# Kernel change: sums of the first two pairs moved to VectorE, small products regrouped behind P5 and P7

**Trace summary.** The page is one execution under the profiler, slowest core; times in us unless marked ns, Lnnn a source line. Parts: engine busy times, 40 slices in busy tenths (PEclk is TensorE's granted clock), DMA queues, the critical chain, the costliest instruction groups (busy, mean ns, idle before and its releaser), DMA issues.

```text
span 1539.1 us, 31987 instructions
## 1 busy us (share of the span) xinstructions
PE 1526.1 (99%) x9049; PEld 1274.3 (83%) x9049; DVE 959.8 (62%) x1424; ACT 690.2 (45%) x1391; POOL 593.1 (39%) x587
## 2 busy tenths in 40 slices
PE   9899999999999999999999999999999999999998
PEld 7688888888888888888888888888888888888887
DVE  7966666566666566665666655666656666566654
ACT  5544444444444444444444444444444444444443
POOL 5534434333443244343333432444424434333440
PEclk9999999999999999999999999999999999999999
DMA  8454544544446445455454454444544544544452
GB/s 286 149 151 123 169 152 143 175 128 143 150 140 184 143 126 162 143 162 163 127 157 150 140 177 144 132 150 139 178 151 120 171 149 146 173 130 143 150 154 84
DMA packets 119361, 233.00 MB, mean 151 GB/s; under 512 B 17842, under 2 KB 50612, under 8 KB 119348
## 3 DMA queue, kind: packets, MB, share of 16 engines
q1 hardware_dynamic: 118772, 231.81, 49.1%
q10 hardware_dynamic: 576, 1.05, 0.2%
HBM read 164.10 MB, written 68.68 MB: 151 GB/s over the span
## 4 chain that ended last, share of the span: by engine, by line
PE 96%; DVE 2%; DMA 1%; issue 1%; ACT 0%; POOL 0%; SPq 0%; DVEq 0%; POOLq 0%
PE a_ps L368 44%; PE b_ps L368 22%; PE d_ps L379 6%; PE c_ps L379 4%; PE xa_ps L388 4%; PE out_ps L403 4%; PE out_ps L405 4%; PE out_ps L404 4%; PE a_ps L395 2%; PE c_ps L395 1%; PE b_ps L395 1%; DMA x_raw<-x_t_dram 1%; DVE z_parts L985 0%; DVE w_parts L904 0%; DMA arena<-w_t_dram 0%
## 5 line engine op out<-in xcount | busy, mean ns | idle before, releaser
L368 PE MATMUL a_ps<-w_parts,x_hi 128*128 128x512 f32 x2016 | 624.0, 391 | 0.7 <-DVE x_lo L931 0.7
L368 PEld LDWEIGHTS a_ps<-w_parts,x_hi 128*128 128x128 f32 x2016 | 377.5, 188 | 76.8 <-DVE x_lo L931 1.1
L368 PE MATMUL a_ps<-w_parts,x_lo 128*128 128x512 f32 x1008 | 393.5, 390 | 0.0
L368 PE MATMUL b_ps<-w_parts,x_hi 128*128 128x512 f32 x1008 | 315.7, 394 | 0.0
L931 DVE TENSOR_TENSOR x_lo<-x_sum,x_hi 128x512 fp32r<-128x512 f32 x252 | 180.9, 718 | 154.2 <-ACT x_hi L672 154.0
L1180 POOL TENSOR_TENSOR wc_raw<-wc_raw,ident 128x128 f32<-128x128 f32 x128 | 85.6, 689 | 429.1 <-DMA wc_raw<-cond_w_dram 429.1
L368 PEld LDWEIGHTS a_ps<-w_parts,x_lo 128*128 128x128 f32 x1008 | 189.7, 188 | 40.6
L368 PEld LDWEIGHTS b_ps<-w_parts,x_hi 128*128 128x128 f32 x1008 | 184.7, 188 | 41.8 <-issue 6.1
L931 DVE TENSOR_TENSOR x_lo<-x_raw,x_hi 128x512 fp32r<-128x512 f32 x127 | 120.9, 952 | 132.6 <-ACT x_hi L672 132.6
L672 ACT CAST x_hi<-x_sum 128x512 fp32r<-128x512 f32 x252 | 156.3, 621 | 103.7 <-PE a_ps L368 58.2
L368 PE MATMUL b_ps<-w_parts,x_lo 128*128 128x512 f32 x504 | 196.7, 390 | 0.0
(11 more groups left out here) (111 smaller groups left out, 2228.6 us busy)
## 6 DMA issues: line engine op xcount, KB each, us to landing
b_sel<-b_scratch SPq DMA_DIRECT2D x512, 128.0 KB, 2.7
x_raw<-x_t_dram SPq DMA_DIRECT2D x63, 1024.0 KB, 5.6
out_dram<-out_a SPq DMA_DIRECT2D x128, 256.0 KB, 2.1
out_dram<-out_b SPq DMA_DIRECT2D x128, 256.0 KB, 5.5
a_sel<-a_t_dram SPq DMA_DIRECT2D x128, 128.0 KB, 4.7
wc_raw<-cond_w_dram SPq DMA_DIRECT2D x128, 64.0 KB, 4.7
arena<-w_t_dram SPq DMA_DIRECT2D x2, 1024.0 KB, 8.8
arena<-w_t_dram ACTq DMA_DIRECT2D x4, 256.0 KB, 5.2
```

The source lines that it names most:

```text
L368: mm = nc.tensor.matmul(bank[:, :], lhs[home[s]][:, t], w_parts[s][:, v, k, :], start=OPENS[s] and k == 0 and v == 0 and lhs is x_hi, stop ...
```

**Old kernel.**

| what | us |
|---|---|
| median of 3 runs (range) | 1539.41 (1539.2 to 1540.72) |
| the profiled execution's own time | 1540.92 |
| its span in the trace | 1539.1 |
| TensorE matmul (PE) busy | 1526.1 (99%) |
| TensorE weight load (PEld) busy | 1274.3 (83%) |
| VectorE (DVE) busy | 959.8 (62%) |
| ScalarE (ACT) busy | 690.2 (45%) |
| GpSimd (POOL) busy | 593.1 (39%) |
| chain that ended last: PE share | 96% |
| chain: DVE share | 2% |

**Reference program.**

```python
def reference(x, cond, adapter_idx, weights, W, A, Bm, scalings):
    # x: (128, 128, 1024), weights: (200, 128, 128), W: (1024, 1024)
    # A: (8, 16, 1024), Bm: (8, 1024, 16), all float32
    x = x + jnp.einsum('bct,bcd->bdt', x, weights[cond])
    H = jnp.einsum('btd,od->bto', x, W)
    xa = jnp.einsum('btd,brd->btr', x, A[adapter_idx])
    delta = jnp.einsum('btr,bor->bto', xa, Bm[adapter_idx])
    delta = delta * scalings[adapter_idx][:, None, None]
    return x + (H + delta)
```

**Modification.** B22 is loaded in two halves with a semaphore each. In the first two pairs all sums of x blocks, the small sums, the identity added to the condition matrix and its low part are made by VectorE and no longer by GpSimd, in a new order; the two first output copies of Z12 and Z21 move from VectorE to ScalarE. The semaphores of the output copies are renamed for that. In each even pair the seven small products, before in four groups of 2, 2, 2 and 1, come in two: four of them right after product 1, three after product 4. Results that were added to m1 and p2_b from one half of d_ps, in three additions, are now held in both halves and added in four. The loop of VectorE begins one round later, with pairs 2 and 3 written ahead of it. The number and the shapes of the matmuls stay as they were.

```diff
-            load_w(B22, KH, KH, HALF, b22_loaded)
+            load_w(B22[:, 0:1024], KH, 2, HALF, b22_loaded[0])
+            load_w(B22[:, 1024:2048], KH + 2, 2, HALF, b22_loaded[1])
...
                 small_product(c_ps, 1, S1_, 0, t1_parts, True)
-                pe.wait_ge(m1_ready, p + 1)
-                product(2, p, 1)
-                pe.wait_ge(p2_copied, 2 * i - 1)
                 small_product(c_ps, 0, A12_, 1, w_parts[3][:, :, 2:4, 0:QUARTER], False)
                 pe.wait_ge(y_lo_ready, 6 * i - 5 + S2_)
                 pe.wait_ge(small_lo_ready, 3)
-                pe.wait_ge(p2_added, 3 * i - 2)
-                small_product(d_ps, 0, S2_, 0, t_parts[:, 1, :, :, :], False)
+                small_product(d_ps, 1, S2_, 0, t_parts[:, 1, :, :, :], False)
+                pe.wait_ge(m1_ready, p + 1)
+                product(2, p, 1)
                 pe.wait_ge(xa_lo_ready, 2 * p + 2)
                 pe.wait_ge(u2_ready, p + 1)
...
                 low_rank(a_ps[0], 1, 0)
                 product(4, p, 1)
+                pe.wait_ge(p2_copied, 2 * i - 1)
+                pe.wait_ge(b_sel_loaded[0], 64 * (p + 1))
+                low_rank(c_ps, 0, 0).then_inc(lr11_done, 1)
                 pe.wait_ge(y_lo_ready, 6 * i - 5 + S4_)
                 small_product(c_ps, 1, S4_, 0, w_parts[3][:, :, 2:4, QUARTER:2 * QUARTER], False)
-                pe.wait_ge(b_sel_loaded[0], 64 * (p + 1))
-                low_rank(c_ps, 0, 0).then_inc(lr11_done, 1)
                 pe.wait_ge(y_lo_ready, 6 * i - 5 + S3_)
-                pe.wait_ge(p2_added, 3 * i - 1)
+                pe.wait_ge(p2_added, 4 * i - 1)
                 small_product(d_ps, 0, S3_, 0, t_parts[:, 0, :, :, :], False)
+                pe.wait_ge(y_lo_ready, 6 * i - 5 + A22_)
+                pe.wait_ge(small_lo_ready, 4)
+                small_product(d_ps, 1, A22_, 0, n_parts[:, :, :, :], False)
                 pe.wait_ge(m5_ready, p + 1)
                 product(5, p, 1)
-                pe.wait_ge(y_lo_ready, 6 * i - 5 + A22_)
-                pe.wait_ge(small_lo_ready, 4)
-                pe.wait_ge(p2_added, 3 * i)
-                small_product(d_ps, 0, A22_, 0, n_parts[:, :, :, :], False)
                 low_rank(b_ps, 0, 1).then_inc(lr12_done, 1)
                 pe.wait_ge(z_sum_ready, 3 * p + 2)
...
...
                 product(1, p, 0)
                 pe.wait_ge(m1_ready, p + 1)
-                pe.wait_ge(p2_copied, 2 * i)
+                pe.wait_ge(p2_added, 4 * i)
                 product(2, p, 0)
...
                 act.wait_ge(m1_ready, p)
-                act.wait_ge(small_done, 7 * i - 4)
+                act.wait_ge(small_done, 7 * i - 3)
                 nc.scalar.copy(p2_b[:, QUARTER:HALF], c_ps[:, QUARTER:HALF]).then_inc(p2_copied, 1)
             def keep_p4(i):
                 act.wait_ge(small_done, 7 * i + 1)
-                nc.scalar.copy(p2_b[:, 0:QUARTER], d_ps[:, 0:QUARTER]).then_inc(p2_copied, 1)
+                nc.scalar.copy(p2_b[:, 0:QUARTER], d_ps[:, QUARTER:HALF]).then_inc(p2_copied, 1)
...
-            for h in range(2):
-                act.wait_ge(t_ready, 5 + h)
-                w_high(6, slice(1024 * h, 1024 * (h + 1)))
+            act.wait_ge(t_ready, 5)
+            w_high(6, slice(0, 1024))
+            out_copy(0, Z12, first=True)
+            out_copy(0, Z21, first=True)
+            act.wait_ge(t_ready, 6)
+            w_high(6, slice(1024, 2048))
             x_high(6, 1, 0, 1, second=True)
             z_high(1, Z11, a_ps[1])
+            z_high(1, Z22, a_ps[1])
             x_high(2, 2, 1, 1)
-            z_high(1, Z22, a_ps[1])
...
                 take_u2(p, bank)
+                y_high(A22_, p, i)
                 x_high(2, p + 1, 0, i + 1)
-                y_high(A22_, p, i)
                 x_high(0, p + 1, 0, i + 1)
                 z_high(p, Z11, bank)
+                keep_p4(i)
                 z_high(p, Z22, bank)
                 x_high(1, p + 1, 0, i + 1)
-                keep_p4(i)
...
-            def add_p2(i, nth):
-                dve.wait_ge(small_done, 7 * i - 6 + (1, 4, 6)[nth])
-                if nth < 2:
-                    dve.wait_ge(m1_ready, 2 * i + 1)
-                else:
-                    dve.wait_ge(p2_copied, 2 * i - 1)
-                dst = (m1[:, 0:QUARTER], m1[:, QUARTER:HALF], p2_b[:, QUARTER:HALF])[nth]
-                nc.vector.tensor_tensor(dst, d_ps[:, 0:QUARTER], dst, ALU.add).then_inc(p2_added, 1)
+            def add_p1_p6(i):
+                dve.wait_ge(small_done, 7 * i - 2)
+                dve.wait_ge(m1_ready, 2 * i + 1)
+                nc.vector.tensor_tensor(m1[:, :], d_ps[:, :], m1[:, :], ALU.add).then_inc(p2_added, 1)
+                dve.wait_ge(p2_added, 4 * i - 3)
+                nc.vector.tensor_tensor(m1[:, QUARTER:HALF], d_ps[:, 0:QUARTER], m1[:, QUARTER:HALF], ALU.add
+                                        ).then_inc(p2_added, 1)
+            def add_p6(i):
+                dve.wait_ge(p2_copied, 2 * i - 1)
+                nc.vector.tensor_tensor(p2_b[:, QUARTER:HALF], d_ps[:, QUARTER:HALF], p2_b[:, QUARTER:HALF], ALU.add
+                                        ).then_inc(p2_added, 1)
+            def add_p1_p7(i):
+                dve.wait_ge(p2_copied, 2 * i)
+                dve.wait_ge(p2_added, 4 * i - 1)
+                both = p2_b[:, :].rearrange("p (h o) -> p h o", h=2)
+                nc.vector.tensor_tensor(both, d_ps[:, None, 0:QUARTER].to_broadcast([P, 2, QUARTER]), both, ALU.add
+                                        ).then_inc(p2_added, 1)
             def sum_m1(p, i):
                 dve.wait_ge(prod_done, 6 * p - 5)
                 dve.wait_ge(p2_copied, 2 * i)
-                dve.wait_ge(p2_added, 3 * i)
+                dve.wait_ge(p2_added, 4 * i)
...
+            def left_sum(s, p, slot):
+                a11, a12 = x_raw[slot][:, 0, 0:HALF], x_raw[slot][:, 0, HALF:2 * HALF]
+                a21, a22 = x_raw[slot][:, 1, 0:HALF], x_raw[slot][:, 1, HALF:2 * HALF]
+                s1, s2 = x_sum[0][:, :], x_sum[1][:, :]
+                first, second = {1: (a21, a22), 2: (s1, a11), 4: (a11, a21), 5: (a12, s2)}[s]
+                if s == 1:
+                    dve.wait_ge(x_loaded[slot], 16)
+                    if p == 1:
+                        dve.wait_ge(b_lo_ready, 3)
+                elif s in (2, 5):
+                    dve.wait_ge(sum_ready, 4 * p - (3 if s == 2 else 2))
+                if p == 2:
+                    dve.wait_ge(x_lo_ready, PLACE[s] + 1)
+                nc.vector.tensor_tensor(left(s, slot), first, second, ALU.add if s == 1 else ALU.subtract
+                                        ).then_inc(sum_ready, 1)
+            def small_sum(n):
+                dst, first, second = ((T1_, B12_, B11_), (T3_, B22_, B12_), (T2_, B22_, T1_), (N4_, B21_, T2_))[n]
+                if n:
+                    dve.wait_ge(small_sum_ready, n)
+                nc.vector.tensor_tensor(dst, first, second, ALU.subtract).then_inc(small_sum_ready, 1)
+            def wc_eye(p):
+                dve.wait_ge(wc_loaded, 32 * (p + 1))
+                for j in range(2):
+                    op = nc.vector.tensor_tensor(wc_raw[:, j, :], wc_raw[:, j, :], ident[:, :], ALU.add)
+                op.then_inc(wc_eye_added, 1)
+            def wc_low(p):
+                dve.wait_ge(wc_hi_ready, p + 1)
+                nc.vector.tensor_tensor(wc_lo[:, :, :], wc_raw[:, :, :], wc_hi[:, :, :].bitcast(F32), ALU.subtract
+                                        ).then_inc(wc_lo_ready, 1)
...
+            dve.wait_ge(b_loaded, 16)
+            nc.vector.tensor_tensor(x_sum[0][:, :], b_raw[:, 0:HALF], b_raw[:, HALF:2 * HALF], ALU.subtract
+                                    ).then_inc(b_diff, 1)
             for c in range(3):
                 b_low(c)
-            xa_low(0, 0)
             w_low(5, 7, slice(0, 1024))
             w_low(5, 8, slice(1024, 2048))
+            xa_low(0, 0)
             dve.wait_ge(b12_loaded, 16)
             for h in range(2):
                 cols = slice(1024 * h, 1024 * (h + 1))
...
             dve.wait_ge(t_ready, 2)
             dve.wait_ge(w_lo_ready, 10)
             right_sum(T2, B22, T1)
+            wc_eye(0)
+            left_sum(1, 1, 0)
             x_low(0, 1, 0, second=True)
+            left_sum(2, 1, 0)
+            wc_low(0)
             x_low(1, 1, 0, second=True)
             z_sum(0, Z11, None, first=True)
             z_sum(0, Z22, d_ps, first=True)
             z_sum(0, Z12, None, first=True)
-            x_low(2, 1, 0, second=True)
+            left_sum(4, 1, 0)
             z_low(0, Z11, None)
             z_low(0, Z22, None)
+            left_sum(5, 1, 0)
             w_low(2, 11)
+            x_low(2, 1, 0, second=True)
             z_low(0, Z12, None)
+            wc_eye(1)
             xa_low(1, 1)
             right_sum(T3, B22, B12)
             z_low(0, Z21, a_ps[0])
             x_low(3, 1, 0, second=True)
+            dve.wait_ge(t_ready, 3)
```

(135 more changed lines are left out.)

**Estimate beforehand.** The prediction took TensorE to bound the kernel, busy 1526.1 of 1539.1 us. Its terms were 1539.4 + 29.5 (31 waits of 0.95) - 6 (first two pairs) = 1563, taken as 1562 us, range 1553 to 1568.

**Outcome.** Run time went up by 1.9%.

The changed kernel takes 1568.72 us (median of 5 runs, 1568.22 to 1568.98) against 1539.41 us before. The ratio is 1.0188 with a 95% interval of 1.0175 to 1.0201: 29.3 us slower. The profiled execution has a span of 1566.9 us against 1539.1. The profiled execution of the kernel before took 1540.92 us, 1.5 us more than its median, so the spans differ by 27.8 us only.

A forecast was written before the change was run, and what follows sets the result against it.

The forecast's parts named there:

- The cause of the outcome: Even pairs: both small products move ahead of product 2, so TensorE stands until ScalarE's copy to u2 ends; 29.5 us lost.
- the price of one stand: Before the low rank into a_ps: 0.79 us to the copy's end, 0.05, 0.07, slow restart; 0.95 us in each even pair.
- a slow restart: After TensorE's wait for u2 in each even pair: included in the 0.95 us a pair, without a size of its own.
- fewer switches between widths: Product widths in the pairs: fewer switches save at most some tenths of a microsecond per pair; left out of the forecast.
- the first pairs: First two pairs: GpSimd's sums go to VectorE; about 6 us gained of 5.3 us idle and about 2 us clock loss.
- The clock: Second stretch of the first two pairs: granted clock of 0.79, about 2 us lost, counted among what could be gained.
- The sum: Whole kernel: 1539.4 + 29.5 - 6 = 1563, taken as 1562 us; 0.94 chance of slower.

**Why the prediction was right in its mechanism and short in its size.**

- **The cause of the outcome, foreseen.** The prediction said that with both small products moved ahead of product 2 nothing is left between product 2 and the low rank into a_ps, which must wait until ScalarE has copied a_ps to u2, and that TensorE stands there in each of 31 even pairs. That is where the time went: two pairs took 48.28 us instead of 47.23, which makes 32.8 us in 31 rounds (1.057 us each, unrounded), and the better start gave some of it back. The trace after has 31 waits of TensorE for that copy, 26.7 us by its brackets, where the matmuls of the kernel before had none. With the c_ps low rank and two other small products (1.66 us of work) put over the copy and nothing else altered, the kernel took 1534.12 us instead of 1568.72. With one small product of 0.72 us over it, it took 1546.48. With the regrouping alone, on the old first pairs, it took 1571.87 against 1539.13 before.
- **The step that failed: the price of one stand.** The prediction took 0.95 us, from a copy over 0.79 us after the slot and 0.12 us more until the matmul, plus a little for a slow restart. Measured were 0.20 until the copy starts, 0.59 for it, 0.23 until the matmul and 0.11 by which the following matmul comes late: 1.13 us. The part up to the copy's end was right (0.79); the 0.12 from there to the matmul was taken from an odd pair, where TensorE was still running matmuls, and it was 0.23 after a stand; the late follower was counted with 0.04 and cost 0.11. Against that about 0.06 us a round is saved: with the copy covered two pairs took 47.17 us, 47.23 before. The likely reason, fewer switches between widths, which the prediction named and left out, was not tested by itself. The net is 1.06 us a round and 32.8 us in all (32.7 with the regrouping alone) instead of 29.5, so this term was 3.3 us too small.
- **The second miss: the first pairs.** The prediction credited the move of the sums from GpSimd to VectorE with 6 us. Alone it measured 4.4 (1534.77 against 1539.13), and on top of the regrouping 3.2 (1568.72 against 1571.87). It did what was said in the stretch that was looked at: TensorE's 5.3 us of idle time from 50 to 70 us shrank to 0.9, and that lies in pair 2 already. But pair 2 was not looked at. TensorE now arrives there before VectorE has finished its work, which includes the sums that it took over, stands 2.0 and 1.4 us for low parts, and 4.2 us are handed back. With the old order of small products 3.6 us are handed back; there the second stand, 0.9 us, is for an addition into m1.
- **The clock.** The prediction counted 2 us for a granted clock of 0.79 from 60 to 70 us. In the profiled execution of the kernel before, the end of that stretch ran at the lower of the clock's two levels, 1.2 instead of 2.4 GHz (0.50 of full speed from 66 to 72 us), after TensorE had stood 1.10 and 0.66 us for VectorE. Two matmuls of 512 columns started 0.43 us apart:

```profile
69.12 0.63 PE L404 MATMUL out_ps<-z_parts,wc_hi 128*128 128x512 f32 x1
69.55 0.63 PE L405 MATMUL out_ps<-z_parts,wc_lo 128*128 128x512 f32 x1
```

  With the regrouping alone, on the same first pairs, the same two started 0.23 us apart:

```profile
68.61 0.39 PE L404 MATMUL out_ps<-z_parts,wc_hi 128*128 128x512 f32 x1
68.84 0.39 PE L405 MATMUL out_ps<-z_parts,wc_lo 128*128 128x512 f32 x1
```

  There TensorE had stood 1.06, 0.66 and 1.73 us and was busy even less from 60 to 70 us, 6.55 us, but the clock stayed at 1.00, and it reached pair 2 at 70.54 us and not at 72.67. So these 2.1 us belonged to one execution, not to the kernel. The times say the same: of 13 executions of the kernel before three took 1540.9 to 1541.3 us, with a mean clock of 0.997, and ten took 1538.7 to 1539.4 us, with 0.999 or 1.000. The profiled one (1540.92 us, 0.997) is like the three, and the median of 1539.4 from which the prediction subtracted is like the ten. So these 2 us could not be gained from it. For the same reason TensorE's lead at pair 2, 8.3 to 9.1 us against the profiled execution, is only 6.2 to 7.0 us against 70.54.
- **The sum.** The size of one stand accounts for 3.3 us of the miss, the first pairs for 1.6, and rounding the sum down from 1562.9 to 1562 for 0.9. 1539.4 + 32.7 - 4.4 = 1567.7, against 1568.72 measured; the forecast of 1562 was 6.7 us low, and its upper end of 1568 was passed by 0.7. About 1 us stays open: the first pairs brought 4.4 us alone and 3.2 on top of the regrouping, and the runs are not exact enough to tell the two apart.
- **Why VectorE got faster.** In the kernel before, low parts of 128x512 took 1.77 us beside GpSimd's sums (four of them between 58 and 65 us); in the changed kernel, with GpSimd idle, such low parts take 0.68. An addition with one input from PSUM kept its 0.68 us beside the same sums. Three lines of before, then one of after:

```profile
61.13 6.79 POOL L1175 TENSOR_TENSOR arena<-arena 128x512 f32<-128x512 f32 x4
...
63.33 1.77 DVE L931 TENSOR_TENSOR x_lo<-x_raw,x_hi 128x512 fp32r<-128x512 f32 x1
65.02 0.68 DVE L978 TENSOR_TENSOR u<-b_ps,u 128x512 f32<-128x512 f32 x1
```

```profile
58.83 0.69 DVE L939 TENSOR_TENSOR x_lo<-x_raw,x_hi 128x512 fp32r<-128x512 f32 x1
```

  The Trainium skill, in SBUF — State Buffer, section "SBUF: two separate sides", says that VectorE with two SBUF inputs and GpSimd take a shared pair of ports as an exclusive lock, so that one blocks while the other runs. The trace agrees: 1.77 us beside GpSimd and 0.68 alone, and again 1.2 us in the changed kernel from 67.5 us on, when GpSimd's y sums start. Which operation held the lock at each moment was not measured.

**What to carry to other kernels.**

When independent work is moved away from between a producer and the copy that the next step waits for, price what is left bare: on the engine that waits, the whole chain from the free slot to the next start, with the late restart, times the rounds. Grouping work of one kind is only worth having where the group does not leave such a copy uncovered; here the four small products could go ahead, once three other pieces took their place. When a start-up stretch is made shorter, look at the next stretch too: here the work that was moved onto the busiest helper engine was waited for there. And before a loss that one profiled execution shows is counted as gain, compare that execution's own time with the median: here they were 1540.92 and 1539.41 us, and 2 us of the loss were in no typical execution.

**What the runs showed of the hardware that was not expected.**

- After a stand of TensorE for a semaphore of ScalarE, here the copy of a_ps to u2, the first matmul starts 0.23 us after the copy's end, and the next comes 0.34 us later instead of 0.23. Per stand this is 0.34 us beyond the wait for the copy itself; it was there for a bare copy (1.02 us gap) and for a nearly covered one (0.31 us).
- The waits in brackets understate a stand: 0.86 us shown for 1.13 us lost, and 0.15 us shown for 0.42, because a matmul's end is modelled 0.16 us behind the slot's end and the restart is not counted.
- The granted clock from 60 to 70 us was 0.79 in one execution and 1.00 in another with the same first pairs, with TensorE busy 7.09 and 6.55 of 10 us. The first reached pair 2 2.1 us later.
